# A graph network on one core: six products a visit into a bank that nothing reads

### What is the reference?

```python
Q = (x @ WQ + bQ).reshape(num_nodes, HEADS, d_k)      # HEADS 8, d_k 8
K = (x @ WK + bK).reshape(num_nodes, HEADS, d_k)
V = (x @ WV + bV).reshape(num_nodes, HEADS, d_k)
query, key, value = Q[j], K[i], V[i]
h = jax.nn.silu(edge_attr @ We1 + be1)
bias = h @ We2 + be2
scores = jnp.sum(query * key, axis=-1) / math.sqrt(d_k) + bias
alpha = graph_softmax(scores, j, num_nodes)
attn_out = segment_sum((alpha[..., None] * value).reshape(-1, DIM), j)
...
messages = x[src] + x[dst] + edge_attr                 # fourth layer
out = jax.ops.segment_sum(messages, dst, num_segments=x.shape[0])
```

### What was edited?

At the end of each visit, behind the accumulation and its semaphore, PE multiplies the bf16 identity with 384 columns of `q3` six times, into a PSUM bank of its own. Nothing waits for them and nothing reads the bank.

```diff
@@ -38,6 +38,7 @@
 RUN_BIT, RUN = 15, 4
+IDLE_WORK = 6
 FRONT = RUN * G
@@ -2164,6 +2165,7 @@
                     acc = ph.ps("acc", [P, BANK])
+                    kept_busy = ph.ps("kept_busy", [P, BANK])
@@ -2413,6 +2415,9 @@
                                             last = nc.tensor.matmul(acc[:, 0:2 * F + H2], into[:, g, j, :], values[:, h, j, :],
                                                                     start=False, stop=True, skip_group_check=True)
                                         last.then_inc(s_half, 1)
+                                        for n in range(IDLE_WORK):
+                                            nc.tensor.matmul(kept_busy[:, 0:6 * F], ident16[:, :],
+                                                             q3[:, 0:2, :, :].rearrange("p w n f -> p (w n f)"), start=True, stop=True)
```

### What did one profiled run look like?

The page is one execution under the profiler, slowest core; times in us unless marked ns, Lnnn a source line. Parts: engine busy times, 40 slices in busy tenths (PEclk is TensorE's granted clock), DMA queues, the critical chain, the costliest instruction groups (busy, mean ns, idle before and its releaser), DMA issues. The chain is left out here.

```text
span 2855.3 us, 67301 instructions
## 1 busy us (share of the span) xinstructions
PE 2175.7 (76%) x14142; PEld 1653.0 (58%) x14143; DVE 1897.7 (66%) x7115; ACT 665.6 (23%) x1207; POOL 1719.7 (60%) x1770
## 2 busy tenths in 40 slices
PE   2588888988888888886799847666676666666658
PEld 2355555555555555555699746555565555555647
DVE  7877777777777777756566656565565655565655
ACT  1333333333323233331000112222222222222210
POOL 0677777777777777740000156777767777777622
PEclk6799999999999999995799655565565666555558
DMA  2354545444544454452100033333333333333320
GB/s 63 111 141 130 142 129 143 130 139 130 143 130 139 127 141 130 140 109 61 32 1 1 22 68 78 80 85 82 85 79 81 85 85 81 84 83 83 79 45 13
DMA packets 433016, 264.85 MB, mean 93 GB/s; under 512 B 342822, under 2 KB 384661, under 8 KB 432949
## 3 DMA queue, kind: packets, MB, share of 16 engines
q0 software_dynamic: 68544, 171.40, 23.0%
q1 hardware_dynamic: 294418, 50.75, 9.3%
q10 hardware_dynamic: 69986, 41.88, 4.8%
HBM read 227.37 MB, written 15.97 MB: 85 GB/s over the span
## 5 line engine op out<-in xcount | busy, mean ns | idle before, releaser
L911 POOL DMA_INDIRECT edges_rows<-table,edges_idx x888 | 882.3, 994 | 308.1 <-issue 232.7
L2201 POOL DMA_INDIRECT all_arena<-table_kv,edges_idx x810 | 776.9, 959 | 301.7 <-issue 223.0
L1089 PE MATMUL edges_radial_ps<-edges_rows,edges_into_w 128*128 x1776 | 462.4, 397 | 94.4 <-SPq L928 75.4
L2413 PE MATMUL edges_acc<-edges_values,edges_into 128*128 128x136 f32 x1848 | 473.5, 421 | 9.6 <-DMA edges_values<-in_edge_attr 7.4
L998 DVE TENSOR_SCALAR edges_cell<-first_ramp,first_strip_key,first_key 128x400 bf16<-128x400 f16 x1184 | 452.5, 382 | 0.0
L1089 PEld LDWEIGHTS edges_radial_ps<-edges_rows,edges_into_w 128*128 128x128 f32 x1776 | 320.2, 191 | 219.3 <-issue 178.1
L2413 PEld LDWEIGHTS edges_acc<-edges_values,edges_into 128*128 128x128 f32 x1848 | 393.7, 300 | 35.5 <-DVE edges_values L2305 14.8
L2383 PE MATMUL edges_t_ps<-all_ident,edges_into 128*128 128x128 bf16 x930 | 146.0, 290 | 338.8 <-DVE edges_into L2278 333.4
L997 DVE TENSOR_SCALAR edges_low<-first_places,first_src_low 128x128 bf16<-128x128 bf16 x1184 | 329.4, 278 | 0.0
L2383 PEld LDWEIGHTS edges_t_ps<-all_ident,edges_into 128*128 128x128 bf16 x930 | 71.8, 121 | 378.1 <-DVE edges_into L2278 360.7
L2288 DVE COPY edges_idx<-all_arena x308 | 65.8, 214 | 318.8 <-issue 160.1
(11 more groups left out here) (393 smaller groups left out, 2482.2 us busy)
## 6 DMA issues: line engine op xcount, KB each, us to landing
edges_values<-in_edge_attr SPq DMA_DIRECT2D x924, 32.0 KB
all_arena<-all_arena ACTq DMA_DIRECT2D x50, 400.0 KB
edges_rows<-table,edges_idx POOLq DMA_INDIRECT x888
all_arena<-in_edge_attr ACTq DMA_DIRECT2D x51, 256.0 KB
all_arena<-table_kv,edges_idx POOLq DMA_INDIRECT x810
edges_bias<-bias_kept SPq DMA_DIRECT2D x308, 12.0 KB
bias_kept<-edges_bias_out ACTq DMA_DIRECT2D x52, 64.0 KB
radial<-edges_radial_out ACTq DMA_DIRECT2D x25, 130.0 KB
```

The source lines that it names most:

```text
L911: pool.indirect_dma_start(rows[:, n, :], None, table0, bass.IndirectOffsetOnAxis(ap=idx[:, n:n + 1], axis=0)).then_inc(s_rows[g], 16)
L1089: last = nc.tensor.matmul(radial_ps[:, 0:ROW0], into_w[:, h, j, :], rows[:, bass.ds(slot + h * G + j, 1), :].squeeze(1), start=False, stop ...
L2201: pool.indirect_dma_start(rows[:, n, :], None, table_kv, bass.IndirectOffsetOnAxis(ap=idx[:, n:n + 1], axis=0)).then_inc(s_rows[g], 16)
L2413: last = nc.tensor.matmul(acc[:, 0:2 * F + H2], into[:, g, j, :], values[:, h, j, :], start=False, stop=True, skip_group_check=True)
```

### How fast was the old version?

| | before |
|---|---|
| median of 3 runs | 2852.07 us (2850.73 to 2853.11) |
| profiled execution | 2857.09 us, span 2855.3 us |
| mean granted TensorE clock | 0.789 of full speed |
| PE busy | 2175.7 us (76%), 14142 products |
| VectorE busy | 1897.7 us (66%) |
| GpSimd busy | 1719.7 us (60%) |
| ScalarE busy | 665.6 us (23%) |
| visits of the attention stage | 308 (L2296 and L2288, once a visit) |
| gathers of the attention stage | 810 (270 groups of three tiles) |

### What was expected?

GpSimd's gathers were taken to set the attention stage's pace, its 69.5 us of idle time bounding any gain. 2852 - 19 - 5 + 10 = 2838 us, with 2800 to 2890 us in 8 of 10 cases.

### What happened to the run time?

New time over old: 1.0033, so close to no change.

| | before | after |
|---|---|---|
| median of 10 runs each | 2850.43 us (2843.66 to 2853.87) | 2860.21 us (2852.12 to 2864.29) |
| ratio | | 1.0033 (95% interval 1.0023 to 1.0043) |
| profiled execution | 2857.09 us, span 2855.3 us | 2864.29 us, span 2862.5 us |
| attention stage, first gather to last weighing, in the profiled execution | 1080.5 us | 1085.9 us |
| granted clock in that stage | 0.595 | 0.941 |

The kernel is slower by 0.33%, 2850.43 x 0.0033 = 9.4 us. I had forecast 2838 us. The filler (the six added products) did to the clock what it was meant to do, and the time went the other way.

The account below looks back on a forecast made before the run.

Parts of the forecast that it names:

- disturbances take 10 us: Attention stage: late transfers, and some visits at 4.8 us, give back about 10 us of the gain.
- GpSimd sets the pace, three gathers take 3.7 us: Attention stage: three gathers for a visit with new rows last 3.7 us; beyond that GpSimd idles only 69.5 us.
- The filler lifts the clock: Attention stage: at 1.2 GHz PE's visit takes 4.8 us, above the gathers' 3.7 us, so never idle, lifting the clock.
- At the high clock the filler fits into PE's waits: Attention stage: at 2.4 GHz PE's visit takes 2.4 us with filler, well below the gathers' 3.7 us.
- Visits that reuse gathered rows get 0.4 to 0.6 us shorter, 19 us, and 5 us at the changes: Attention stage: 38 visits reusing rows save about 19 us; some of 25 window changes save perhaps 0.2 us each, 5 us.
- The groups gathered ahead absorb part of a long visit: Attention stage: if the clock falls back at times, two groups GpSimd gathers ahead absorb part of a long visit.

### Why was the prediction wrong?

I had forecast 2838 us from 2852 us: the filler raises PE's clock, it hides in PE's waits, faster visits behind the changes of window give back 24 us, and disturbances take 10 us. Measured was a ratio of 1.0033 (1.0023 to 1.0043), 9.4 us slower.

**The main cause.** The filler stands between one visit's accumulation and the next query, and the query starts only as the filler ends. Behind a change of window (the step from one group of 128 nodes to the next) PE has just been idle, 3.82 us at one such change, and runs at the lower clock. There the first visit's six products take 2.13 us (2.04 us on average over 24 changes, 1.14 us in the three visits behind it), and VectorE idles 2.15 us for the query (0.23 us before). From first to fourth weighing of a window it takes 8.38 us instead of 7.80 us. At four of the changes, where GpSimd has nothing to gather for a whole pass of four visits, it waits for the end of such a burst (9.73 us instead of 8.45 us at one), and GpSimd's gathers set the pace: between first and last gather 5.6 us were added, 4.1 us of them at these four. Without filler in those four visits of each window, and with it in all others, the kernel took 1.0001 (0.9990 to 1.0012) of the time before. With the filler in those visits alone it took 1.0022 (1.0012 to 1.0032), with twice the filler there 1.0066 (1.0053 to 1.0079). With all of it moved behind the query it took 0.9994 (0.9984 to 1.0004). So it is neither the number of products nor PE's time, but what they stand in front of. How much of the loss needs the lower clock, and how much would be left if all six-product fillers ahead of a query took 1.14 us, was not tried.

**"GpSimd sets the pace, three gathers take 3.7 us": right.** A gather took 0.96 us and 0.28 us of issue in both kernels, and windows with 33 gathers lasted some 42 us in both.

**"The filler lifts the clock": right.** The granted clock in the attention stage went from 0.595 to 0.941, between the two levels of 1.2 and 2.4 GHz. The six products took 1.14 us at the higher level and 2.13 us at the lower, where I had 1.0 and 2.1 us. The Trainium skill says in "TensorE: Matmul & The Clock Gate", section "Wait — 56ns, not 53.3ns?", that back-to-back matmuls start N ÷ 1.2 GHz apart while the array is cold. By that page an estimate for 384 columns is 320 ns. The trace agrees: in the filler of 2.13 us the weight loads, one for each product, start at 2116.31, 2116.63 and 2116.95 us, 320 ns apart.

**"At the high clock the filler fits into PE's waits": the step that failed.** It holds where GpSimd sets the pace: with twelve products a visit in all passes but a window's first, the kernel took 1.0011 (1.0000 to 1.0022) of the time before. It fails in the first pass of four visits. There the first two steps took 2.09 and 2.28 us before the change, near VectorE's pace and not 3.7 us, and PE was busy 3.00 of 3.00 us in one such stretch, so it had no wait to hide in. The clock is low just there, behind PE's idle time: 0.50 in the 3 us that follow it in the changed kernel. I had averaged PE's waits over the stage and read the 25 changes of window only as a place of gain.

**"Visits that reuse gathered rows get 0.4 to 0.6 us shorter, 19 us, and 5 us at the changes": mis-sized.** Such visits stand mostly behind the changes of window, where the steps between weighings took 2.09, 2.28 and 3.43 us before the change. The first two are close to what VectorE needs (2.97 of 3.00 us busy once PE is faster), and in the third VectorE waited 1.2 us on average for the transfer of the bias. With twelve filler products set into PE's idle time at the start of each window, none behind the accumulations of its first pass and six a visit in later passes, they took 2.09, 2.03 and 3.07 us, and the kernel 0.9985 (0.9976 to 0.9994) of the time before: 4.3 us, not 24. The forecast had read the quick visits of one stretch (2028 to 2036 us, one every 2.4 us at a mean clock of 0.83) as what a higher clock gives. A window began there, with weighings at 2026.57, 2028.66 and 2031.05 us, and the clock was 0.50 in the first of these steps and 0.56 in the second: the visits were quick at the lower clock too, behind a pause of 7.0 us in which six gathers ran ahead.

**"The groups gathered ahead absorb part of a long visit": right, but too small.** The first pass lasts 0.58 us longer on average in 24 windows, 13.9 us together; the stage of the profiled runs grew by 5.4 us, and the four longest spacings between gathers by 4.1 us (37.2 to 41.3 us). I had 10 us given back against 24 us won; it was about 9 us given back against nearly nothing.

**Rivals.** Gathers got slower by contention, 961 ns against 959 ns: with the filler moved behind the query, all 1848 products still there, they took 956 ns, so the filler is not what moves them. Code ahead of the stage: the stage began 2.7 us later in the profiled run of the changed kernel (1667.4 us against 1664.7 us), but over the eight profiled kernels, whose instructions there are the same, it began between 1651.0 and 1667.4 us, so that this part is scatter. How the 9.4 us divide between the stage's 5.4 us and the rest can't be read from one execution each; that all of it goes with the filler in the first pass rests on the timed runs.

### What carries over to other kernels?

Filler that holds an engine's clock is only free in front of an instruction that has to wait anyway. Put it behind the last result that another engine waits for, not ahead of the next one, and look at the bursts after each stall separately: here the clock was lowest and the filler longest (2.13 us against 1.14 us) just where the pipeline caught up. Before counting on a faster engine, read in that burst which engine is full and which transfer arrives last.

### What was not expected of the hardware?

- From 2000 to 2012 us PE was busy 9.99 us before the change, with 69 products, and the granted clock stayed at 0.50. In the changed kernel it was 1.00 over the same stretch with nearly the same busy time, 9.94 us, and 96 products. So equal busy shares don't mean equal clocks.
- The higher level did not last through a burst even after twelve filler products in a row at the start of a window: 1.00 in the five microseconds with the filler, 0.82 and 0.61 in the next two stretches of 3 us, where PE was busy 2.21 and then 3.00 us.
- The start of the attention stage scattered over 16.4 us among profiled executions with the same instructions ahead of it, more than the effect under study. Stage lengths (1080.5 us before, 1078.7 to 1100.1 us in the others) told the kernels apart better than spans.
